# Routing tables, drain pieces, pad stores and extra TensorE products in a fused mixture-of-experts and attention block

## The diff under test

It touches the end of attention and the first nine tiles of the second expert part. On VectorE the first table's computation in step 14 is cut in two: `half_tiles` goes ahead of batch 13's normalisation, the other pieces go into step 15 behind its row maximum; batch 14's normalisation goes ahead of batch 15's transposition; step 16 runs whole before the experts' loop. The drain pieces of TensorE, VectorE and ScalarE move forward, most by half a tile, and the turn and reading of the second table from (7, 0) to (7, 1). Four of the eight pad stores of the second part go from SyncE's queue to ScalarE's, one each at tiles 5 to 8. TensorE gets 4, 8 and 6 products of 128x512 bf16 in step 15 and 8 behind it, whose results nobody reads.

```diff
@@ sync: store_pads
-                for e in range(EXPERTS):
+                for e in range(EXPERTS // 2 if L else EXPERTS):
@@ scalar: drain
-                if (j, half) == (0, 1):
+                if (j, half) == (0, 0):
                     straight_step(step, BATCH)
-                if (j, half) == (1, 1):
+                if (j, half) == (1, 0):
                     straight_step(step, BATCH + 1)
-                if (j, half) == (3, 0):
+                if (j, half) == (2, 1):
                     straight_step(step, BATCH + 2)
+                if half and 0 <= j - PAD_TILE < EXPERTS // 2:     # PAD_TILE = 5
+                    act.wait_ge(pads_known, 2)
+                    e = EXPERTS // 2 + j - PAD_TILE
+                    row = act.value_load(pad_row[1][0:1, e:e + 1], min_val=0, max_val=(SPARE - 1) * P)
+                    act.dma_start(xs_d[1][bass.ds(row, P), :], pads[:]).then_inc(pads_stored[1], 16)
@@ vector: step, step_but_norm
                 step_but_norm(b, s, have)
-                if have(-1):
-                    normalise(b - 1)
                 if b == COUNT_STEP:                               # COUNT_STEP = 14
                     half_tiles(1)
-                    segment_ends(1)
-                    segment_of_tile(1)
-                    tile_table(1)
+                if have(-1) and b != BATCH - 1:
+                    normalise(b - 1)
...
                         last = tile_statistics((b + 4) * 2 + t, 4 * s + t)
+                if b == COUNT_STEP + 1:
+                    segment_ends(1)
+                    segment_of_tile(1)
+                    tile_table(1)
...
                     route_onehot(choice)
+                if b == BATCH - 1:
+                    normalise(b - 1)
                 if have(0):
                     turn(b, s)
@@ vector: before the experts, and drain
-            straight_step(step_but_norm, BATCH)
+            straight_step(step, BATCH)
-                if (j, half) == (0, 0):
-                    normalise(BATCH - 1)
-                if (j, half) == (1, 0):
+                if (j, half) == (0, 1):
                     straight_step(step, BATCH + 1)
-                if (j, half) == (2, 1):
+                if (j, half) == (2, 0):
                     straight_step(step, BATCH + 2)
-                if (j, half) == (3, 1):
+                if (j, half) == (3, 0):
                     straight_step(step, BATCH + 3)
-                if (j, half) == (4, 1):
+                if (j, half) == (4, 0):
                     dve.wait_ge(counted, 4)
...
-                if (j, half) == (5, 0):
+                if (j, half) == (4, 1):
                     segment_ends(3)
...
-                if (j, half) == (7, 0):
+                if (j, half) == (7, 1):
                     read_table(3, O_B, TABLE_IN_O)
@@ tensor
+            def keep_clock(n, bank):
+                for k in range(n):
+                    mm(PS[:, bank, :], ones_b[:], mask_b[:], start=True, stop=True)
...
             def step(b, s, have):
+                if b == BATCH - 1:
+                    keep_clock(4, QK_B)
                 step_products(b, s, have)
+                if b == BATCH - 1:
+                    keep_clock(8, QK_B)
...
+                if b == BATCH - 1:
+                    keep_clock(6, QK_B)
                 step_turns(b, s, have)
...
             pe.wait_ge(s_read, BATCH)
+            keep_clock(8, QK_B)
@@ tensor: drain
                 if (j, half) == (-1, 1):
                     straight_step(step_products, BATCH)
+                    straight_step(step_weigh, BATCH)
                 if (j, half) == (0, 0):
-                    straight_step(step_weigh, BATCH)
+                    straight_step(step_turns, BATCH)
                 if (j, half) == (0, 1):
-                    straight_step(step_turns, BATCH)
+                    straight_step(step_products, BATCH + 1)
                 if (j, half) == (1, 0):
-                    straight_step(step_products, BATCH + 1)
-                if (j, half) == (1, 1):
                     straight_step(step_turns, BATCH + 1)
+                if (j, half) == (2, 0):
+                    straight_step(step_products, BATCH + 2)
                 if (j, half) == (2, 1):
-                    straight_step(step_products, BATCH + 2)
+                    straight_step(step_turns, BATCH + 2)
                 if (j, half) == (3, 0):
-                    straight_step(step_turns, BATCH + 2)
-                if (j, half) == (3, 1):
                     straight_step(step_products, BATCH + 3)
-                if (j, half) == (4, 1):
+                if (j, half) == (4, 0):
                     pe.wait_ge(gl_done, AHEAD + GATES0 + BATCH)
                     rank(1, GROUPS - 1, O_B, RANK_AT)
                     count(TILES, O_B, COUNT_AT)
-                if (j, half) == (7, 0):
+                if (j, half) == (7, 1):
                     turn_table(3, O_B, TABLE_IN_O)
```

More of the change, by code:

```diff
@@ L1517 @@
 COUNT_STEP = 14
+PAD_TILE = 5
 def straight_step(step, b):
```

## What the kernel has to compute

```python
def ffn(x):                                   # gate_w (8,128), w1 (8,128,512), w2 (8,512,128)
    top_idx = argmax(einsum('bsd,ed->bse', x, gate_w) + gate_b + expert_bias, -1)
    out = zeros_like(x)
    for e in range(8):
        mask = (top_idx == e)[..., None]
        h = relu(x @ w1[e] + b1[e])
        out = out + mask * (h @ w2[e] + b2[e])
    return out

x = x + 0.5 * ffn(layernorm(x))
x = x + attention(layernorm(x))               # causal, i - j < 32, softmax, out @ Wo + bo
x = x + 0.5 * ffn(layernorm(x))
```

## Baseline

| | |
|---|---|
| median of 3 runs | 391.9 us (387.43, 391.9, 392.09) |
| the profiled execution: time, span of the profile | 390.2 us, 388.4 us |
| PE busy | 328.7 us, 85% |
| DVE (VectorE) busy | 282.8 us, 73% |
| ACT (ScalarE) busy | 249.3 us, 64% |
| POOL (GpSimd) busy | 262.0 us, 67% |
| mean granted TensorE clock | 0.976 |
| chain that ended last, by engine | PE 69%, ACT 9%, DVE 8%, issue 7%, POOL 4% |

### Profiler output for the unedited kernel

How to read it: one execution, slowest core, us unless ns; L and a number is a source line. 1 busy time by engine, 2 the same in 40 slices (tenths; PEclk the granted TensorE clock), 3 DMA queues, 4 the chain that set the end, 5 groups by cost and what they waited for, 6 DMA issues and landing times.

```text
span 388.4 us, 16746 instructions
## 1 busy us (share of the span) xinstructions
PE 328.7 (85%) x6226; PEld 303.2 (78%) x6226; DVE 282.8 (73%) x944; ACT 249.3 (64%) x579; POOL 262.0 (67%) x300
## 2 busy tenths in 40 slices
PE   0855869999999987789899998889739998999995
PEld 0744759999999876678777787778628987999995
DVE  3755358777778558877888787777884688877773
ACT  2607226677777789778888787778422545777773
POOL 8378778755555877555588888877726767755554
PEclk9999999999999999999999999999965999999999
DMA  7999474555350030000010101010114234655100
GB/s 210 366 326 252 139 221 141 147 159 139 104 167 25 11 91 25 3 4 3 7 45 17 46 17 58 6 51 13 45 44 128 81 113 148 170 152 139 61 18 10
DMA packets 33697, 37.86 MB, mean 97 GB/s; under 512 B 5549, under 2 KB 28210, under 8 KB 33616
## 3 DMA queue, kind: packets, MB, share of 16 engines
q1 hardware_dynamic: 27184, 23.64, 22.1%
q0 software_dynamic: 5568, 12.73, 9.4%
q10 hardware_dynamic: 864, 0.42, 0.5%
HBM read 20.06 MB, written 17.63 MB: 97 GB/s over the span
## 4 chain that ended last, share of the span: by engine, by line
PE 69%; ACT 9%; DVE 8%; issue 7%; POOL 4%; DMA 1%; DVEq 1%; POOLq 0%; ACTq 0%
PE PS L1211 63%; ACT QH L669 3%; POOL sorted_x L492 2%; PE PS L1260 2%; ACT OT L696 2%; PE PS L1216 2%; ACT ROWS L605 2%; POOL rstd L509 1%; DMA ROWS<-in_L_attn_x 1%; PE PS L1307 1%; PE PS L1361 1%; ACT VB L704 1%; ACT E L684 1%; DVE hT L970 1%; ACT E L678 0%
## 5 line engine op out<-in xcount | busy, mean ns | idle before, releaser
L1211 PE MATMUL PS<-xT,w1s 128*128 128x128 f32 x624 | 87.0, 283 | 3.0 <-DVE w1s L951 1.9
L1211 PE MATMUL PS<-w2s,hT 128*128 128x128 f32 x624 | 83.2, 276 | 1.9 <-DVE xs L987 1.8
L492 POOL DMA_INDIRECT sorted_x<-ROWS,slot x64 | 64.3, 1005 | 29.1 <-issue 16.0
L1211 PEld LDWEIGHTS PS<-xT,w1s 128*128 128x128 f32 x624 | 79.2, 198 | 5.5 <-issue 4.1
L1211 PEld LDWEIGHTS PS<-w2s,hT 128*128 128x128 f32 x624 | 76.2, 192 | 2.7 <-ACT w2s L634 1.5
L627 ACT ACTIVATE hT<-PS,B 128x128 f32<-128x128 f32 x156 | 49.1, 364 | 37.2 <-PE PS L1211 36.8
L970 DVE TENSOR_SCALAR hT<-PS,B 128x128 f32<-128x128 f32 x156 | 47.6, 347 | 20.1 <-PE PS L1211 18.4
L499 POOL DMA_INDIRECT y_by_token<-xs x39 | 38.2, 980 | 28.0 <-DVE xs L987 23.9
L499 POOL DMA_INDIRECT out_x<-xs x39 | 38.7, 991 | 25.8 <-DVE xs L987 20.0
L528 POOL TENSOR_TENSOR PU<-PT,C 128x1024 f32<-128x1024 f32 x16 | 32.4, 2024 | 29.3 <-DVE PT L1023 29.3
L634 ACT ACTIVATE w2s<-W 128x512 f32 x78 | 49.1, 629 | 0.1
(11 more groups left out here) (121 smaller groups left out, 664.3 us busy)
## 6 DMA issues: line engine op xcount, KB each, us to landing
xs<-sorted_x SPq DMA_DIRECT2D x78, 130.0 KB, 2.3
sorted_x<-pads SPq DMA_DIRECT2D x16, 130.0 KB, 2.1
ROWS<-in_L_attn_x SPq DMA_DIRECT2D x8, 256.0 KB, 6.1
W<-in_L_ffn_w SPq DMA_DIRECT2D x1, 2048.0 KB, 8.7
ROWS<-y_by_token SPq DMA_DIRECT2D x8, 256.0 KB, 3.8
sorted_x<-pads SPq DMA_DIRECT2D x2, 910.0 KB
sorted_x<-ROWS,slot POOLq DMA_INDIRECT x64, 2.6
y_by_token<-xs POOLq DMA_INDIRECT x39, 2.4
```

What stands on the lines that cost most here:

```text
L492: pool.indirect_dma_start(out=xs_d[L], out_offset=bass.IndirectOffsetOnAxis(ap=slot[L][:, t:t + 1], axis=0), in_=ROWS[:, t, :], in_offset= ...
L1211: return nc.tensor.matmul(*a, skip_group_check=True, **k)
```

## Expected

VectorE was taken to set the pace from 277 to 304 us, with TensorE nearly full after the drain. Gains of 0.2, 2 and 1.3 us summed to 3.5 us: about 388 us against 391.9, range 383.5 to 391.5.

## On the chip

The kernel now needs 0.59% more time.

The changed kernel took 393.16 us (median of 37 runs, 389.43 to 398.73), the kernel before beside it 390.93 us (37 runs, 386.39 to 393.18). The ratio is 1.0059, 95% interval 1.0039 to 1.0080: slower by 0.6%. The profiled execution took 394.95 us with a span of 393.1 us. Every ratio in this text leaves out the runs that lie more than 1.5% above the fastest of their kernel (five of the 37 of the changed kernel, three of 12 with the drain's order put back, two of 12 with the idle products and the early normalisation alone, none of the other variants); the medians are of all runs, and by the medians these three ratios would be 1.0057, 1.0009 and 0.9971.

What follows compares the result with a forecast made beforehand.

Steps and rivals of the forecast that it cites:

- The failed step: End of attention, VectorE: cutting the table wins the 1.50 us copy if ahead of GpSimd's product; net gain 0.2 us.
- The second half of the step: Step 15: earlier row maximum, but later table, TensorE's turn of it and gate product, VectorE waiting; 0.2 us gain overall.
- The pad stores only keep the loads ahead: Second expert part: pad stores only keep loads ahead of the earlier tiles; no gain in us assigned.
- The clock's term: End of attention: with most clock held, 10.94 us of half-clock products lose some 4 us, VectorE's replies hiding half; 2 us.
- The price of an idle product: End of attention, TensorE: 0.2 us each, estimated from four masks in 0.39 us; 26 make 5 us, partly in waits.
- The strongest way that the prediction named to the other side: End of attention: clock still drops before the table's turn, idle products take 0.4 us each; 394 us, no separate chance given.
- The drain's term: Drain, about 304 to 326 us: half the 2.5 us of TensorE's waits is to be had; 1.3 us.

## Looking back

### Why the prediction was wrong

It forecast 388 us, 3.5 us less than the 391.9 us that were known: 0.2 us from the cut of the first table and 2 us from the clock at the end of attention, 1.3 us from the new order of the drain. The kernel became slower by 0.6% (393.16 against 390.93 us, interval 1.0039 to 1.0080).

The main cause is the cut of the first table, which the prediction had priced as a gain of 0.2 us. With the table alone put back into one piece behind batch 13's normalisation, the changed kernel took 1.0009 of the time before instead of 1.0059; with all pad stores on SyncE's queue in both, it took 0.9987 instead of 1.0037. That is 0.5% each time, with intervals that just miss each other in the first pair and overlap in the second. The cut as the only change cost 0.3% (interval 1.0001 to 1.0060). What happens is this. GpSimd's mask product starts right behind VectorE's transposition and lasts 2.0 us. Before, VectorE used that time for the normalisation, which reads PSUM and ran at its usual 0.32 and 0.42 us (`rden` and `ON`), and only the rest fell on a copy of the table (1.50 us). With the cut, the table's pieces come first: the copy slips in ahead of GpSimd, as predicted, but a comparison of the counts with the table's steps (`r_steps`), both of whose inputs lie in SBUF, takes 2.13 us instead of 0.34 and ends 0.2 us behind GpSimd's product. It took 2.12 to 2.15 us in each of the five profiles with the cut and 0.33 or 0.34 us in each of the five without. The normalisation waits behind it and starts 3.25 us later, though it could have run. The Trainium skill says this in SBUF — State Buffer, section "Who interferes with whom": a VectorE instruction with two SBUF inputs contends with a GpSimd instruction that reads SBUF, and one with at most one SBUF input outside the two-port performance modes does not. The trace agrees in both halves, with 2.13 us for the first kind and 0.42 us for `ON`.

The failed step, then, was the win that the prediction saw in the 1.50 us copy "if it now comes ahead of GpSimd's product". The condition came true, and the copy fell to 0.13 us; but the prediction looked at the one stretched row and put at nothing what would happen to the operations behind it. The copy won 1.37 us, and the comparison lost 1.79 us in the same place. The second half of the step failed by its size. That the row maximum would come earlier, and the table's turn and the gate product behind it later, so that VectorE would wait, was all seen, and it came: the maximum 2.2 us earlier (8.18 against 10.35 us behind VectorE's residual in step 14), the turn 3.0 us later. It was netted to a gain of 0.2 us, and measured as a wait of 0.99 us and a subtraction 0.99 us later.

"The pad stores only keep the loads ahead" was wrong in its sign. On SyncE's queue all eight stores go out in 8.8 us. Tied to ScalarE's tiles 6 to 9, the last one goes out 13 us after the places are known (318.41 to 331.34 us), and the 14th tile, which needs all eight, comes 0.88 us late; with the table put back the wait was 1.69 us, without the idle products 2.35 us. Each store also keeps ScalarE from its next copy for 0.9 us. Putting the stores back took about 0.2% off twice (1.0059 to 1.0037; 1.0009 to 0.9987), each time inside the intervals; the wait itself is shown by the trace.

The clock's term, some 2 us with the early normalisation, was about right. In the 16 us at the end of attention the changed kernel's granted clock was 0.95, and 0.57 with the 26 idle products left out; without them the kernel was another 0.3% slower (1.0093 against 1.0059, intervals that overlap). With the early normalisation as the only changes, they made the kernel 0.55% faster (interval 0.9910 to 0.9980), 2.1 us; by the medians, 389.64 against 390.76 us, it is 1.1 us. The price of an idle product, estimated at 0.2 us, does not follow from the row that was named for it, four products of 32 rows each in 0.39 us; it came out at 0.22 us at the full clock and 0.43 us at half. The strongest way that the prediction named to the other side, a clock that falls ahead of the table's turn and idle products at half clock in front of the weighted sum, does occur (with the pad stores put back, eight of them took 3.43 us there), but the changed kernel's profile has these eight in 1.89 us and the loss all the same.

The drain's term, 1.3 us, did not come: the new order alone measured 1.0004 (0.9979 to 1.0030). The longest wait behind VectorE's tables went from 1.02 to 0.96 us: moving the pieces half a tile moved the tables with them.

Priced each against the kernel before, the parts do not add up: a gain of 0.55%, 0.3% for the cut, nothing for the drain's order and 0.2% for the pads make about nothing, and 0.59% was measured. Put in one after another, the ratios are 0.9945 with the idle products and the early normalisation, 0.9987 with the drain's order as well, 1.0037 with the cut, 1.0059 with the pad stores. The first is clear of 1, and the cut's step of 0.5% is there a second time, as said. The step of 0.4% for the drain's order is not settled: its two intervals overlap, and the last tile's addition of the two profiles starts 110.24 and 110.27 us behind the residual. With the drain's order alone put back into the changed kernel, the ratio was 0.9997, but five of those twelve runs took 394.41 to 396.82 us. So whether the order costs something in company of the other parts stays open.

The profiles suggest where the cut costs more in company of the other parts than alone. Counted from VectorE's residual just ahead of the changed code, and with idle products and the new drain in both, the 13th tile is turned 3.4 us later with the cut than without it (59.39 against 55.96 us, and 59.29 against 55.84 us with the pad stores on SyncE's queue). With the idle products and the old drain it was 1.6 us (57.44 against 55.81 us), with neither it was not later at all (56.82 against 57.43 us). Of the 3.43 us, 1.4 us are there at the experts' first `up` product (25.48 against 24.07 us), another 1.4 us come by the fourth tile, around a fall of the granted clock to 0.67 from 301 to 306 us, and 0.7 us behind the eighth tile, around a fall to 0.68 from 324 to 328 us. The second fall stands at the same place, 48 to 53 us behind the residual, in all three profiles that have both the cut and the idle products, and in none of the other seven; the first, a fall apart from the long one at the end of attention, is in the changed kernel's profile alone. These are single profiles: that the falls of the clock make up the rest of the measured 0.59% is not shown.

### What to carry to other kernels

When work is moved into another engine's shadow, ask which of the operations in the queue can run beside that engine, and leave those there: here the one that reads PSUM fits beside GpSimd's product and the ones with two SBUF inputs do not. Transfers that all have to land before a load belong on a queue that nothing else holds; halving the number on each queue is worth nothing if the second queue gives them out once per tile. And price the parts of a change one by one: one part here was worth 0.55%, and the others took back that and more.

### What the runs showed that was not expected

- Products whose results nobody reads pay on a starved TensorE: with 26 of them, 0.22 us each at the full clock, the granted clock of the stretch was 0.75 to 1.00 in six profiles instead of 0.52 to 0.57 in four without, and the kernel with them and the early normalisation alone ran 0.55% faster than before.
- Some 26 to 29 us behind the residual, at the experts' first products or the last weighted sum, TensorE stood 1.0 to 2.0 us with nothing awaited that the profile shows (1.55 us in the changed kernel, at 301.94 us). This is so in all six profiles with idle products and in none of the four without. Earlier in attention all ten profiles have such stops; why they come, and what they cost, is open.
- A VectorE operation of 160 elements a partition lasted 2.13 us instead of 0.34 us where a GpSimd product had started 0.11 us before it; a like operation of the same size (`r_full`), started 0.12 us ahead of that product, took its usual 0.32 us.
- Behind a wait of 2.35 us for a load, in the full stream of expert tiles, the clock was at half for the next tile: eight products took 1.93 us where 1.06 us is usual, and the tile after it was turned 3.59 us later in place of 1.90, 1.7 us on top of the wait. Behind a wait of 1.69 us in another profile the clock stayed up.
